# Expert rows scattered with addition into the output, one tile fewer, and wider value products

### What is the reference?

```python
attn = jax.nn.softmax(scores, axis=-1)
context = jnp.einsum('bqk,bkh->bqh', attn, V)
return context @ Wo + bo
```

```python
gates = jax.nn.softmax(x @ Wg + bg, axis=-1)
_, top_idx = jax.lax.top_k(gates, K)                      # K = 2
g = gates * mask; g = g / max(sum(abs(g)), EPS)
h = gelu(einsum('btd,edh->bteh', x, W1) + b1)             # 256 -> 1024
eo = einsum('bteh,ehd->bted', h, W2) + b2                 # 1024 -> 256
x = x + einsum('bte,bted->btd', g, eo)
```

### Which lines change?

The last experts' rows are 264 words long in place of 256; five of the new words hold the token's two slots, its two weights and its place, from which a tile finds the weight and the destination of each of its rows. x is stored to the output at the start of the slot stage. In `wide_experts` every tile's rows are multiplied by their weights and scattered by GpSimd to the output with addition, each scatter waiting for the one before; the second DRAM buffer's stores and `combine` go. The loops over tiles are unrolled, there are 3 input and 4 result buffers instead of 2 and 2, and 39 tiles instead of 40. The value products of the first attention become 96 columns wide for all chunks.

```diff
-M3 = Experts("m3", 8, 2, 1024, None, P, 2 * T + 8, ACT.Gelu, 8)
+M3 = Experts("m3", 8, 2, 1024, None, P, 2 * T + 7, ACT.Gelu, 8)
+WIDE_PAYLOAD = D + 8
+SLOTS, SLOT_WEIGHTS, DROP_TO = slice(D, D + 2), slice(D + 2, D + 4), slice(D + 4, D + 5)
...
-                    nc.tensor.matmul(out_ps[:, 0:LH_OUT], k.ones3[:, :], none3[:, :], start=True, stop=False, skip_group_check=True)
+                    nc.tensor.matmul(out_ps[:, 0:WIDE_OUT], k.ones3[:, :], none3[:, :], start=True, stop=False, skip_group_check=True)
...
-                            last = nc.tensor.matmul(out_ps[:, 17 * h0:17 * h1], probs_t[t % 2][0:n, c, :], values[0:n, b, c, 0:17 * (h1 - h0)],
+                            last = nc.tensor.matmul(out_ps[:, 17 * h0:17 * h0 + WIDE], probs_t[t % 2][0:n, c, :], values[0:n, b, c, :],
...
-        xs, slot = s.pair("xs", [P, D]), s.pair("slot", [P, K], U32)
+        xs, slot = s.pair("xs", [P, WIDE_PAYLOAD]), s.pair("slot", [P, K], U32)
...
+            @block.sync
+            def _(sp):
+                sp.dma_start(k.out.rearrange("(t p) d -> p t d", p=P), k.x[:, :, :]).then_inc(r.x_stored, 16)
...
+                then(nc.vector.tensor_scalar(r.pos[:, :, :].rearrange("p t k -> p (t k)"), slotf[:, :], 1.0, None, ALU.add))
+                for u in range(2):
+                    then(nc.vector.memset(xs[u][:, :], 0.0))
...
-                    nc.vector.tensor_scalar(xs[u][:, :], row(k.x, t), col(k.mean, t), col(k.rstd, t),
+                    nc.vector.tensor_copy(xs[u][:, SLOTS], row(r.pos, t))
+                    nc.vector.tensor_copy(xs[u][:, SLOT_WEIGHTS], row(r.weights, t))
+                    nc.vector.tensor_scalar(xs[u][:, DROP_TO], col(k.token, t), -1.0, float(T * P + 1), ALU.mult, ALU.add)
+                    nc.vector.tensor_scalar(xs[u][:, 0:D], row(k.x, t), col(k.mean, t), col(k.rstd, t),
...
+            @block.gpsimd
+            def _(pool):
+
+                pool.wait_ge(r.x_stored, 16)
+                for t in range(N):
+                    pool.wait_ge(y_weighted, t + 1)
+                    if t >= 1:
+                        pool.wait_ge(summed, 16 * t)
+                    nc.gpsimd.indirect_dma_start(k.out[:, :], bass.IndirectOffsetOnAxis(dest[:, t:t + 1], 0), y[t % NY][:, :], None,
+                                                 bounds_check=B * S - 1, oob_is_err=False, compute_op=ALU.add).then_inc(summed, 16)
+                pool.wait_ge(summed, 16 * N)
...
+                nc.vector.tensor_scalar(here[:, :], k.iota[:, 0:N], float(P), k.token[:, 0:1], ALU.mult, ALU.add).then_inc(placed, 1)
...
+                def pick(t):
+
+                    dve.wait_ge(x_in[t % NX], 16 * (t // NX + 1))
+                    nc.vector.scalar_tensor_tensor(picked[:, t, :], xb[t % NX][:, SLOTS], here[:, t:t + 1], xb[t % NX][:, SLOT_WEIGHTS],
+                                                   ALU.is_equal, ALU.mult).then_inc(picking, 1)
+                    nc.vector.tensor_scalar(dest[:, t:t + 1], xb[t % NX][:, DROP_TO], -1.0, float(B * S), ALU.mult, ALU.add).then_inc(found, 1)
+
+                def weigh(t):
+                    dve.wait_ge(picking, t + 1)
+                    nc.vector.tensor_reduce(weight[:, t:t + 1], picked[:, t, :], AX, ALU.add).then_inc(found, 1)
...
+                def weigh_y(t):
+                    dve.wait_ge(y_added, t + 1)
+                    dve.wait_ge(found, 2 * (t + 1))
+                    nc.vector.tensor_scalar(y[t % NY][:, :], y[t % NY][:, :], weight[:, t:t + 1], None, ALU.mult).then_inc(y_weighted, 1)
+
+                every_step(N, (0, copy_w1), (0, copy_x), (0, pick), (3, add_b2), (0, weigh), (3, weigh_y))
+        k.result_stored = True
...
             wide_experts(nc, k, m, d, r)
-            combine(nc, k, m, r)
```

More of the change, by code:

```diff
@@ L748, in __init__ @@
         self.rows = ntiles * tile
+        self.zero_rows = next(n for n in (P, 104, 90) if self.rows % (4 * n) == 0)
 M0 = Experts("m0", 64, 8, 192, 128, P, 64, ACT.Silu, 4)
 M2 = Experts("m2", 8, 2, 1024, 538, 90, 48, ACT.Gelu_apprx_tanh, 8)
-M3 = Experts("m3", 8, 2, 1024, None, P, 2 * T + 8, ACT.Gelu, 8)
+M3 = Experts("m3", 8, 2, 1024, None, P, 2 * T + 7, ACT.Gelu, 8)
 NOWHERE = 100000.0
@@ L779, in low_rank_attention @@
         s = Scope(k, ctx, name)
-        fold, values = s.sb("fold", [P, 16, B, J]), s.sb("values", [P, B, len(PROB_CHUNKS), 51])
+        fold, values = s.sb("fold", [P, 16, B, J]), s.sb("values", [P, B, len(PROB_CHUNKS), WIDE])
         drop, masked = s.sb("drop", [P, T, J], U8), s.sb("masked", [P, 6 * J])
-        c3, none3, bo3 = s.sb("c3", [3, 16 * B * J], BF16), s.sb("none3", [3, LH_OUT], BF16), s.sb("bo3", [3, D], BF16)
+        c3, none3, bo3 = s.sb("c3", [3, 16 * B * J], BF16), s.sb("none3", [3, WIDE_OUT], BF16), s.sb("bo3", [3, D], BF16)
         wp = s.sb("wp", [P, DC, D])
@@ L831, in low_rank_attention @@
         gu_ps, shared_ps = [(score_ps[0], score_ps[1], pt_ps[0]), (pt_ps[1], pt_ps[2], out_ps)], [turned_ps, score_ps[2]]
-        pos_ps = score_ps[2][:, 448:448 + E]
+        pos_ps, logit_ps = score_ps[2][:, 448:448 + E], out_ps[:, WIDE_OUT:WIDE_OUT + E]
         def heads(ps, h0, h1):
@@ L1010, in log @@
                     dve.wait_ge(routed, t + 1)
-                    nc.vector.tensor_copy(ahead.logits[:, t, :], out_ps[:, LH_OUT:LH_OUT + E]).then_inc(logged, 1)
+                    nc.vector.tensor_copy(ahead.logits[:, t, :], logit_ps).then_inc(logged, 1)
                 def rank_top(t):
@@ L1343, in route_x @@
                     for c in range(DC):
-                        last = nc.tensor.matmul(out_ps[:, LH_OUT:LH_OUT + E], ahead.xn_t[:, c, t * P:(t + 1) * P], ahead.wr[:, c, :],
+                        last = nc.tensor.matmul(logit_ps, ahead.xn_t[:, c, t * P:(t + 1) * P], ahead.wr[:, c, :],
                                                 start=c == 0, stop=c == DC - 1, skip_group_check=True)
@@ L2821, in wide_experts @@
 def wide_experts(nc, k, m, d, r):
-    HC, R = m.hidden // P, m.tile
+    HC, R, N, NX, NY = m.hidden // P, m.tile, m.ntiles, 3, 4
+    ahead = r.ahead
     with ExitStack() as ctx:
         s = Scope(k, ctx, m.name + "e")
-        xb, xt = s.pair("xb", [R, D]), s.pair("xt", [P, DC, R])
-        w1 = s.pair("w1e", [P, DC, m.hidden])
-        h_t, y = s.pair("ht", [P, HC, R]), s.pair("y", [R, D])
+        xb, xt = [s.sb(f"xb{i}", [R, WIDE_PAYLOAD]) for i in range(NX)], s.pair("xt", [P, DC, R])
+        w1, h_t = s.pair("w1e", [P, DC, m.hidden]), s.pair("ht", [P, HC, R])
+        y = [s.sb(f"y{i}", [R, D]) for i in range(NY)]
+        here, picked = s.sb("here", [R, N]), s.sb("picked", [R, N, m.top])
+        weight, dest = s.sb("weight", [R, N]), s.sb("dest", [R, N], U32)
         turned_ps, y_ps = [s.bank("turned0"), s.bank("turned1")], [s.bank("y0"), s.bank("y1")]
         h_ps = [[s.bank(f"h{u}{half}") for half in range(2)] for u in range(2)]
[L2833 to L2839, removed]
+        x_in, placed, picking, found = s.sems("xin", NX), s.sem("placed"), s.sem("picking"), s.sem("found")
+        turned, copied, w1_copied, made, acted = (s.sem(n) for n in ("turned", "copied", "w1copied", "made", "acted"))
+        y_made, y_added, y_weighted = s.sem("ymade"), s.sem("yadded"), s.sem("yweighted")
+        summed, = s.lasting_sems("summed", 1)
         def owner(eng, t):
-            return eng.value_load(r.owner[0:1, bass.ts(t, 1)], min_val=0, max_val=m.e - 1)
+            return eng.value_load(r.owner[0:1, t:t + 1], min_val=0, max_val=m.e - 1)
         with nc.Block() as block:
@@ L2846, in _ @@
             def _(sp):
[L2847 to L2856, removed]
@@ L2857, in _ @@
-                pipeline(sp, m.ntiles, (0, load), (3, store))
-                for u in range(2):
-                    sp.wait_ge(stored[u], 16 * (m.ntiles // 2 + 1))
+                for t in range(N):
+                    if t >= NX:
+                        sp.wait_ge(turned, t - NX + 1)
+                        sp.wait_ge(found, 2 * (t - NX + 1))
+                    sp.dma_start(xb[t % NX][:, :], r.xbuf[t * R:(t + 1) * R, :]).then_inc(x_in[t % NX], 16)
+            @block.gpsimd
+            def _(pool):
+                pool.wait_ge(r.x_stored, 16)
+                for t in range(N):
+                    pool.wait_ge(y_weighted, t + 1)
[4 more added lines that the diff above has]
+                pool.wait_ge(summed, 16 * N)
@@ L2861, in _, with turn @@
             @block.tensor
             def _(pe):
-                for st in (turned, made, y_made):
-                    pe.sem_inc(st.sem, 2 * st.n)
-                pe.wait_ge(r.ahead.weights_in, 16 * r.ahead.weights_n)
+                pe.wait_ge(ahead.weights_in, 16 * ahead.weights_n)
                 pe.wait_ge(r.w_in, 16 * r.nw)
-                def turn(t, u):
-                    pe.wait_ge(x_in[u], nth(t, u))
-                    pe.wait_ge(copied.sem, copied.at(t - 2, "copied"))
+                def turn(t):
+                    pe.wait_ge(x_in[t % NX], 16 * (t // NX + 1))
+                    if t >= 2:
```

(141 more changed lines are left out.)

### What does the profiler show before the change?

How to read it: one execution, slowest core, us unless ns; L and a number is a source line. 1 busy time by engine, 2 the same in 40 slices (tenths; PEclk the granted TensorE clock), 3 DMA queues, 4 the chain that set the end, 5 groups by cost and what they waited for, 6 DMA issues and landing times. The chain is left out here.

```text
span 2654.7 us, 39197 instructions
## 1 busy us (share of the span) xinstructions
PE 2173.7 (82%) x12438; PEld 1627.6 (61%) x12439; DVE 1143.6 (43%) x3784; ACT 973.0 (37%) x3086; POOL 607.2 (23%) x603
## 2 busy tenths in 40 slices
PE   5997579936679989989989968879995995299991
PEld 3665348724457755567755557758883774299990
DVE  3665324412467753267763335421113665222223
ACT  2543012202356652156662144412222662133340
POOL 4155626633032220022220002210002220400004
PEclk7976769967899999999999977779997997699995
DMA  9600049978140010000000070011116104211113
GB/s 342 228 18 18 21 131 339 339 165 202 48 152 9 10 55 5 33 6 10 10 11 1 5 272 21 17 32 40 34 30 239 33 10 130 72 36 36 36 36 99
DMA packets 148085, 221.06 MB, mean 83 GB/s; under 512 B 34201, under 2 KB 117457, under 8 KB 147014
## 3 DMA queue, kind: packets, MB, share of 16 engines
q1 hardware_dynamic: 109190, 145.54, 16.3%
q0 software_dynamic: 38736, 73.52, 10.0%
HBM read 139.02 MB, written 93.03 MB: 87 GB/s over the span
## 5 line engine op out<-in xcount | busy, mean ns | idle before, releaser
L3314 POOL TENSOR_TENSOR la_invnorm<-la_clamped,all_minushalf 128x16 f32<-128x16 f32 x32 | 92.9, 2904 | 462.7 <-DVE la_clamped L3383 462.7
L3465 ACT ACTIVATE la_probs<-la_probs,la_nb,la_invnorm 128x256 f32<-128x256 f32 x256 | 150.1, 590 | 5.1 <-DVE la_nb L3405 5.1
L2883 PE MATMUL m3e_h_bank<-m3e_xt,m3e_w1e 128*128 128x128 f32 x1280 | 150.8, 276 | 0.1
L2883 PEld LDWEIGHTS m3e_h_bank<-m3e_xt,m3e_w1e 128*128 128x128 f32 x1280 | 147.4, 193 | 0.5 <-DVE m3e_xt L2924 0.5
L2893 PE MATMUL m3e_y_bank<-m_w,m3e_ht 128*128 x640 | 144.6, 379 | 0.0
L897 POOL DMA_INDIRECT m_xbuf<-m0w_rows,m0w_slots x128 | 126.2, 986 | 45.6 <-issue 37.5
L3040 ACT ACTIVATE m2e_ht<-m2e_h_bank,m2w_b 128x270 f32<-128x270 f32 x128 | 62.3, 487 | 179.6 <-PE m2e_h_bank L3005 179.6
L2893 PEld LDWEIGHTS m3e_y_bank<-m_w,m3e_ht 128*128 128x128 f32 x640 | 118.6, 190 | 14.5
L2697 POOL DMA_INDIRECT m_sum<-m0e_y,m0e_dest x64 | 99.0, 1546 | 107.4 <-DVE m0e_y L2806 62.1
L3005 PE MATMUL m2e_h_bank<-m2e_xt,m2w_w 128*128 128x270 f32 x512 | 122.1, 396 | 0.0
L2910 ACT ACTIVATE m3e_ht<-m3e_h_bank,m3w_b 128x128 f32<-128x128 f32 x320 | 89.3, 376 | 85.4 <-PE m3e_h_bank L2883 85.1
(11 more groups left out here) (499 smaller groups left out, 4908.3 us busy)
## 6 DMA issues: line engine op xcount, KB each, us to landing
m0w_wgu<-in_m_gu SPq DMA_DIRECT2D x32, 768.0 KB
m2w_w<-in_m_w SPq DMA_DIRECT2D x16, 1024.0 KB, 12.5
m0e_wd<-in_m_down SPq DMA_DIRECT2D x32, 384.0 KB
m_xbuf<-all_zeros POOLq DMA_DIRECT2D x20, 512.0 KB, 30.2
m_xbuf<-all_zeros POOLq DMA_DIRECT2D x16, 576.0 KB, 18.7
m0w_xb<-m_xbuf SPq DMA_DIRECT2D x32, 288.0 KB
m_xbuf<-all_zeros POOLq DMA_DIRECT2D x24, 360.0 KB, 22.9
m_sum<-all_zeros POOLq DMA_DIRECT2D x16, 512.0 KB, 38.8
```

Of the source, the lines that this page charges most:

```text
L2883: last = nc.tensor.matmul(h_ps[u][half][:, i * R:(i + 1) * R], w1[u][:, c, f0:f0 + P], xt[u][:, c, :], start=c == 0, stop=c == DC - 1)
L3314: nc.gpsimd.tensor_tensor(inv_norm[t % 2][:, :], clamped[t % 2][:, :], k.minus_half[:, :], ALU.pow).then_inc(powered.sem, 1)
L3465: last = nc.scalar.activation(probs[u][:, hh, :], probs[u][:, hh, :], ACT.Exp, bias=nb[u][:, hh:hh + 1], scale=inv_norm[u][:, hh:hh + 1], ...
```

### How fast was the old version?

| what | value |
|---|---|
| median of 3 executions | 2659.33 us (2651.34 to 2660.95) |
| profiled execution, its time / its span | 2656.55 us / 2654.7 us |
| granted TensorE clock, mean | 0.881 |
| busy: PE, DVE, ACT, POOL | 82%, 43%, 37%, 23% |
| first attention, value products, 51 and 34 columns | median 278 ns, weight load 192 ns |
| third attention, value products, 96 columns | median 275 ns, weight load 192 ns |
| slot stage of the last experts, row scatters | 2253.4 to 2296.1 us, 32 scatters of 0.97 us |
| last experts' tiles (2300 to 2450 us) | PE busy 146.6 of 150 us, DMA engines 12%, clock 0.98 |

### What was expected?

The prediction saw a serial tail with TensorE idle, after expert tiles TensorE runs without gaps. Its terms, -52 - 7 + 5 - 4 = -58 from 2659.3, gave 2601 us, 8 times in 10 between 2583 and 2620.

### Faster or slower?

New time over old: 0.9755, so faster.

The changed kernel takes 2593.21 us (median of 8, 2582.88 to 2598.90) where the kernel before takes 2658.55 (8 executions beside it): a ratio of 0.9755, 95% interval 0.9732 to 0.9778. That is 65 us less.

A forecast was written before the change was run, and what follows sets the result against it.

The forecast's parts named there:

- The tail: End of the kernel: 58.7 us after the experts' last bias addition shrink to about 7, as only the last scatter is exposed; -52.
- One tile fewer: Last experts: TensorE runs tiles without gaps, one every 7.25 us, and the pace should hold with added VectorE work; -7.
- The slot stage: Three more small VectorE operations per row block, between a scatter's landing and the next issue, plus two clears; estimated +5.
- The wide value products: First attention: weight loads seem to bind, so width costs little; clock may rise, GpSimd's scatters close behind; -4, 15 either way.
- The rival: Last experts: 39 chained scatters at 9 us each take 351 us, ending near 2674 us; held unlikely, slower outcome given 0.03.

### Why was the prediction right, and where its sizes were off?

The kernel became 65 us faster chiefly because its serial tail is gone. Behind the experts' last product 59.2 us of clearing, gathers, additions and stores had followed with TensorE idle; now 8.15 us follow, so 51.1 us of the 71.0 by which the profiled spans differ come from there (the whole times, as medians, differ by 65). The scatters that replaced the gathers run while TensorE works. With this part of the change alone (narrow products, 40 tiles) the kernel took 2602.05 us against 2648.51, 46 us less. The forecast was 58 us less; it had the main mechanism right, and most of what it fell short is in one term, the width of the value products.

- **The tail, forecast -52, measured -51.1.** The step reckoned that 58.7 us behind the last bias addition shrink to 7 for the last weighting, scatter, landing and closing; they shrank to 7.6. The sum is right, its parts less so: the scatter landed 2.7 us after its start with its issue included, where the forecast added issue and landing up to some 4, and the closing behind the landing was 3.6 us. The two errors partly offset each other.
- **One tile fewer, forecast -7.** The pace stayed at 7.25 us per tile with the added VectorE work, which filled idle time (2.04 us still left before a weight copy, 2.29 before). The new operations are 0.85 us per tile, the forecast had about 1.3. The stretch became 6.0 us shorter; the first tile's up products took 6.34 us in place of 5.07, as TensorE's clock rose from half to full 5.3 us after their start in place of 2.6. Over eight profiles they took 4.80 to 6.35 us, so that 1.3 us is not the tile's. Right.
- **The slot stage, forecast +5, measured +4.2.** In this stage the rows get their slots and are scattered to them. The three added operations stand between a landing and the next issue once in every two blocks; GpSimd waits 1.04 us there in place of 0.51, which makes the 32 scatters 3.4 us longer; the clears and the added position row cost 1.2 before the first, and 0.4 came back behind the last. Right.
- **The wide value products, forecast -4, measured -18 in the profile.** This term was mis-sized. It rested on the right mechanism: twenty products in a row take 2.42 us narrow and 2.47 wide, so the width costs next to nothing (their weight loads, busy for 2.3 of these 2.5 us, are the likely bound; no run shows it), and the clock may rise. But it took GpSimd's scatters, close behind, as a floor and so gave the clock little. With the products alone put back to 51 and 34 columns, and all else as changed, the kernel took 2605.78 us against the changed kernel's 2584.37 on the same chip: 21 us, from four executions each. Two things had been missed. First, GpSimd's scatters were no floor: 128 of them at one per 1.28 us are 164 us, and they took 218.6 us from first to last start before. With the wide products TensorE's clock from 66 to 120 us is 1.00 in place of 0.94, though it is shown busy throughout either way, and from 66 to 340 us 0.78 to 0.83 in place of 0.76 to 0.77. The last of the scatters starts at 327.6 to 334.3 us in four profiles with wide products, at 338.6 to 342.0 in four with narrow ones: 10.5 us earlier in the mean. Second, the forecast did not look behind them: from there to the first adding scatter of the next stage it is 41.1 to 46.1 us with wide products and 48.0 to 54.3 with narrow ones, 7.3 us less in the mean. What shortens this second stretch is not isolated; TensorE's clock from 300 to 370 us is 0.70 before and 0.76 after, but 0.70 too in the kernel with the wide products alone, where the stretch is 42.5 us. That the width moves clock and time together is shown; that all of the time comes through the clock is argued from the runs of twenty products, which themselves get no faster.
- **The rival, a chain of adding scatters slower than the tiles (9 us each against 7.25), forecast not to happen.** It did not. The scatters took 2.7 to 5.3 us from start to landing, and only the last of 39 waited for the one before. But the room is smaller than the end of the trace suggests: the last two scatters start 3.5 us apart, while in the kernel with every scatter done twice they followed at 4.72 us in the mean. With two per tile the chain passed 7.25 us, TensorE waited, and the kernel took 2667 us.

What stays open: applied to the kernel before, the width alone gave 8 us (ratio 0.997, 0.994 to 1.000, so 0 to 16 us), and in the changed kernel 21 us. In the profile of the width alone the first adding scatter of the first experts came 13.3 us earlier and the span was only 7.6 shorter. But from that scatter to the last routing products of the last experts the eight profiles take 1840.7 to 1859.4 us, whatever the width of the value products, and the width alone has the longest. At 1345 to 1365 us, in the second attention, four profiles with wide products are ahead of four with narrow ones by 10.2 us at least and 15.6 in the mean. So one effect of some 16 us, seen through this spread, fits both; it is not proved.

The Trainium skill, "TensorE: Matmul & The Clock Gate", section "Part 1: The HAM clock gate", ties the clock to how busy the engine has been of late, and in "HAM oscillation — how this bites in real kernels" explains its falls by idle gaps. Here the trace agrees only in part: from 230 to 240 us of the kernel before TensorE is busy 5.6 of 10 us at a clock of 0.50, but from 80 to 90 us the profile shows TensorE busy throughout and a clock of 0.75 before the change, 1.00 after it, and from 230 to 240 us of a second profile of the changed kernel it shows TensorE busy 10.0 of 10 us at 0.50.

The Trainium skill, "DMA: Bandwidth & Descriptors", section "Rules for kernel authors", says that an accumulating DMA must wait for an earlier one on the same bytes, as it reads and later writes with nothing held between. No run here leaves that wait out; in the changed kernel it cost nothing before 38 of the 39 scatters, and with the doubled scatters a link took 4.7 us.

### What carries over to other kernels?

Look behind the last product first: work that waits there for the last tile, though it needs one tile at a time, can be given to an idle engine tile by tile, if its chain per tile is shorter than the tile (here 4.7 us against 7.25). Measure that chain under load, by doubling it or from start to landing of each scatter, not at the idle end of the trace. Where a run of products takes the same time whatever its columns (here 2.42 us for twenty with 51 and 34, 2.47 with 96), widening costs next to nothing, and where the granted clock dips although TensorE is shown busy, it is worth a run. A second engine that runs close behind is a floor only if its own minimum, counted in issues, is close to the stage's time (here it was 164 us of 218.6).

### What did the runs show of the hardware?

- With TensorE shown busy 54.0 of 54 us in all eight profiles, the granted clock was 0.94 in the four with 51 and 34 columns per value product and 1.00 in the four with 96. Busy time alone does not tell whether the clock, 2.4 GHz when full, 1.2 when gated, stays up: in one profile of the changed kernel it is 0.50 from 230 to 240 us with TensorE shown busy 10.0 of 10 us.
- Twenty value products with 51 and 34 columns took 2.42 us at full clock and 4.48 at half; with 96 columns 2.47 and 4.58.
- An adding scatter of 128 rows of 1 KB to DRAM, each waiting for the last, cost 4.72 us per link in the mean of a stage in which tiles were loaded and computed for nearly all of the time, and 3.5 us when nothing else ran (2651.03, 2654.56 and 2658.03 us were its last three starts). Its issue alone took 1.54 us, where a gather's took 1.00.
